# Convolution kernel in DRAM with four channels side by side, and Toeplitz loads cut to the entries that can be nonzero

### Which function is being tuned?

```python
def s4d(x, log_dt, A_re, A_im, C_re, C_im, D_skip):
    Bb, L, D = x.shape
    dt = jnp.exp(log_dt)
    A = A_re + 1j * A_im
    C = C_re + 1j * C_im
    dtA = dt[:, None] * A
    dC = C * (jnp.exp(dtA) - 1.0) / A
    powers = jnp.exp(dtA[:, :, None] * jnp.arange(L))
    K = 2.0 * jnp.einsum('dn,dnl->dl', dC, powers).real
    n = 2 * L
    Kf = jnp.fft.rfft(K, n=n, axis=-1)
    xf = jnp.fft.rfft(x, n=n, axis=1)
    y = jnp.fft.irfft(xf * Kf.T[None], n=n, axis=1)[:, :L]
    return y + x * D_skip
```

### Which lines change?

`kdram` becomes [64 groups][384 taps][4 channels][2 halves], so that one offset holds the four channels of a group, and a run along the taps covers all four. The stores in `KGen` and the order of channels inside its small tables follow from that (`listed`). In SBUF the Toeplitz buffer becomes [column][channel][half]. Of each group only the columns are loaded that some kernel can make nonzero: four DMAs, one for each 32 partitions r, of the columns from 96 - 32 r on. Two are issued by ScalarE's queue and two by SyncE's. The corners that are not loaded are set to zero once, by VectorE, at the start of the stage, and TensorE waits for that. TensorE's matmuls are the same in number and size; they address the new layout.

```diff
-        kdram = nc.dram_tensor("s4_kernel", [D, KROW, 2], F16, kind="Internal").ap()
+        kdram = nc.dram_tensor("s4_kernel", [D // 4, KROW, 4, 2], F16, kind="Internal").ap()
...
+        def listed(t):
+
+            if any(t is v for v in (ARE, AIM, CRE, CIM, LDT)):
+                return t.rearrange("p (e g) -> p g e", e=8)
+            return t.rearrange("p (g e) -> p g e", e=8)
...
-                tt(RE, T2, ARE, ALU.mult)
-                tt(IMC, T2, AIM, ALU.mult)
+                tt(listed(RE), listed(T2), listed(ARE), ALU.mult)
+                tt(listed(IMC), listed(T2), listed(AIM), ALU.mult)
...
             def store(self):
                 act.wait_ge(self.s_st, 1)
-                for half in range(2):
-                    act.dma_start(kdram[half * P:(half + 1) * P, 0:127, :].rearrange("d j c -> d (j c)"),
-                                  self.zero[:, 0:254]).then_inc(self.s_kd, 16)
+                act.dma_start(kdram[:, 0:127].rearrange("g j d c -> g (j d c)"), self.zero[0:D // 4, 0:127 * 8])\
+                    .then_inc(self.s_kd, 16)
                 for e in range(8):
-                    act.dma_start(kdram[:, 127:127 + S, :].rearrange("(g e) (a b) c -> e a g (b c)", e=8, b=16)[e],
-                                  self.kp[16 * e:16 * e + 16].rearrange("p g b c -> p g (b c)")).then_inc(self.s_kd, 16)
+                    act.dma_start(kdram[8 * e:8 * e + 8, 127:127 + S].rearrange("q (a b) d c -> a q (b d c)", b=16),
+                                  self.kp[16 * e:16 * e + 16].rearrange("p q b d c -> p q (b d c)")).then_inc(self.s_kd, 16)
...
-        tz = L0.f16(TR, TG, S, 2)
+        tz = L0.f16(TR, S, TG, 2)
...
-                        src = bass.AP(tensor=kdram.tensor, offset=g * (TG * KROW * 2),
-                                      ap=[[2, P], [KROW * 2, TG], [1, 2 * S]])
-                        act.dma_start(tz[:, par].rearrange("p d l c -> p d (l c)"), src).then_inc(self.s_t[par], 16)
+                        for r in (0, 3):
+                            self.load(act, g, par, r)
+
+            def load(self, eng, g, par, r):
+
+                l0 = 96 - 32 * r
+                src = bass.AP(tensor=kdram.tensor, offset=(g * KROW + 32 * r + l0) * (TG * 2),
+                              ap=[[TG * 2, 32], [1, TG * 2 * (S - l0)]])
+                eng.dma_start(tz[32 * r:32 * r + 32, par, l0:S].rearrange("p l d c -> p (l d c)"), src)\
+                    .then_inc(self.s_t[par], 16)
+
+            def sp_part(self, sp):
+                for s_ in s_end:
+                    sp.wait_ge(s_, self.stage)
+                with sp.Fori(0, D // TG // TR) as i:
+                    for par in range(TR):
+                        g = TR * i + par
+                        sp.wait_ge(self.s_tfree, g + 1)
+                        for r in (1, 2):
+                            self.load(sp, g, par, r)
 
             def pe_part(self):
+                pe.wait_ge(a0.s_z, 2)
                 with pe.Fori(0, D // TG // TR) as i:
                     for par in range(TR):
                         g = TR * i + par
-                        pe.wait_ge(self.s_t[par], 16 * (i + 1))
+                        pe.wait_ge(self.s_t[par], 64 * (i + 1))
...
-                            mm3(o, lambda h: tz[:, par, k, 0:P, h], lambda h: uu(h), True, True)
+                            mm3(o, lambda h: tz[:, par, 0:P, k, h], lambda h: uu(h), True, True)
                             for a_, b_ in ((0, 0), (0, 1), (1, 0)):
-                                m = pe.matmul(o[:, 1::2], tz[:, par, k, P:2 * P, a_], uu(b_, 0, 2), start=False,
+                                m = pe.matmul(o[:, 1::2], tz[:, par, P:2 * P, k, a_], uu(b_, 0, 2), start=False,
                                               stop=True, skip_group_check=True)
...
             def dve_part(self):
+                tz32 = shaped(arena[:, tz0:tz0 + TR * TG * S], (TR, S * TG))
+                for r in range(3):
+                    dve.memset(tz32[32 * r:32 * r + 32, :, 0:(96 - 32 * r) * TG], 0.0)
+                dve.drain().then_inc(a0.s_z, 1)
...
             for step_ in STREAM:
+                if step_ is e0:
+                    cv.sp_part(sp)
```

More of the change, by code:

```diff
@@ L1896, in __init__ @@
                 self.kk = self.e2[:, 128:160, :]
-                self.kp = shaped(self.w.rearrange("p a b -> p (a b)")[:, 0:512].bitcast(F16), (32, 16, 2))
-                self.zero = self.w.rearrange("p a b -> p (a b)")[:, 1024:1280].bitcast(F16)
+                self.kp = shaped(self.w.rearrange("p a b -> p (a b)")[:, 0:512].bitcast(F16), (8, 16, 4, 2))
+                self.zero = self.w.rearrange("p a b -> p (a b)")[:, 1024:1536].bitcast(F16)
                 self.s_d = sem("kgen_dve")
@@ L1926, in act_part @@
                 act.activation(tg[:], sc[:, 0:8], ACT.Tanh)
-                step(T1, LDT, ACT.Tanh, scale=1.0 / 16)
+                step(listed(T1), listed(LDT), ACT.Tanh, scale=1.0 / 16)
                 step(T1, RE, ACT.Tanh, scale=0.5)
@@ L1996, in dve_part @@
                 dve.drain()
-                tt(T1, ARE, ARE, ALU.mult)
-                tt(T2, AIM, AIM, ALU.mult)
+                tt(listed(T1), listed(ARE), listed(ARE), ALU.mult)
+                tt(listed(T2), listed(AIM), listed(AIM), ALU.mult)
                 tt(T1, T1, T2, ALU.add)
@@ L2003, in dve_part @@
                 ts(T1, T1, 2.0, None, ALU.mult, None)
-                tt(T2, T4, ARE, ALU.mult)
-                tt(T3, T5, AIM, ALU.mult)
+                tt(listed(T2), listed(T4), listed(ARE), ALU.mult)
+                tt(listed(T3), listed(T5), listed(AIM), ALU.mult)
                 tt(T2, T2, T3, ALU.add)
                 tt(T2, T2, T1, ALU.mult)
-                tt(T3, T5, ARE, ALU.mult)
-                tt(T6, T4, AIM, ALU.mult)
+                tt(listed(T3), listed(T5), listed(ARE), ALU.mult)
+                tt(listed(T6), listed(T4), listed(AIM), ALU.mult)
                 tt(T3, T3, T6, ALU.subtract)
                 tt(T3, T3, T1, ALU.mult)
-                tt(DCR, CRE, T2, ALU.mult)
-                tt(T6, CIM, T3, ALU.mult)
+                tt(listed(DCR), listed(CRE), listed(T2), ALU.mult)
+                tt(listed(T6), listed(CIM), listed(T3), ALU.mult)
                 tt(DCR, DCR, T6, ALU.subtract)
-                tt(DCI, CRE, T3, ALU.mult)
-                tt(T6, CIM, T2, ALU.mult)
+                tt(listed(DCI), listed(CRE), listed(T3), ALU.mult)
+                tt(listed(T6), listed(CIM), listed(T2), ALU.mult)
                 tt(DCI, DCI, T6, ALU.add)
@@ L2054, in dve_part @@
                 dve.drain()
-                dve.tensor_tensor(self.kk[:, :, 0], self.kk[:, :, 0], dsk[:], ALU.add)
+                k0 = self.kk[:, :, 0].rearrange("p (h l) -> p h l", l=8)
+                dve.tensor_tensor(k0, k0, dsk[:].rearrange("p (l h) -> p h l", h=4), ALU.add)
                 dve.drain()
-                dve.tensor_copy(self.kp[:, :, :, 0], self.kk)
+                kk = self.kk.rearrange("p (q d) b -> p q d b", d=4)
+                hi, lo = (self.kp[:, :, :, :, c].rearrange("p q b d -> p q d b") for c in range(2))
+                dve.tensor_copy(hi, kk)
                 dve.drain()
-                dve.tensor_tensor(self.kp[:, :, :, 1], self.kk, self.kp[:, :, :, 0], ALU.subtract)
+                dve.tensor_tensor(lo, kk, hi, ALU.subtract)
                 dve.drain().then_inc(self.s_st, 1)
@@ L2210, in act_part @@
             def act_part(self):
-                act.wait_ge(kg.s_kd, 160)
+                act.wait_ge(kg.s_kd, 144)
                 act.wait_ge(self.s_z, 1)
@@ L2452, in build @@
         cv = Conv()
+        cv.stage = stage[0]
         prog["dve"].append(cv.dve_part)
@@ L2730, in _ @@
             sp.wait_ge(s_zero, 1)
-            sp.dma_start(dsk[0:P:16, :], a["dskip"]).then_inc(s_const, 16)
+            sp.dma_start(dsk[0:P:16, :].rearrange("p (l h) -> p l h", h=4), a["dskip"].rearrange("l (e h) -> e l h", h=4))\
+                .then_inc(s_const, 16)
             sp.dma_start(b1c[:], a["b1"]).then_inc(s_const, 16)
```

### What did one profiled run look like?

How to read it: one execution, slowest core, us unless ns; L and a number is a source line. 1 busy time by engine, 2 the same in 40 slices (tenths; PEclk the granted TensorE clock), 3 DMA queues, 4 the chain that set the end, 5 groups by cost and what they waited for, 6 DMA issues and landing times.

```text
span 2834.3 us, 50909 instructions
## 1 busy us (share of the span) xinstructions
PE 1946.3 (69%) x17290; PEld 1482.8 (52%) x17290; DVE 1690.6 (60%) x4263; ACT 1179.1 (42%) x2860; POOL 1055.7 (37%) x959
## 2 busy tenths in 40 slices
PE   0235557492499967785699878999659996774384
PEld 0212226361377855563577746677548885552262
DVE  8888753525643447876534367888665545766244
ACT  5212210141365635553456546676433433532141
POOL 4299200000156534551266314554315642322322
PEclk9756665596599978996799989999869997776697
DMA  4156129300488927775588729999748872643361
GB/s 125 24 200 226 48 66 298 110 0 0 144 279 250 269 85 195 205 195 147 188 255 265 218 50 230 224 242 218 178 135 266 259 237 82 157 129 107 93 217 60
DMA packets 423976, 473.37 MB, mean 167 GB/s; under 512 B 289216, under 2 KB 373114, under 8 KB 399260
## 3 DMA queue, kind: packets, MB, share of 16 engines
q1 hardware_dynamic: 352716, 388.42, 45.6%
q0 software_dynamic: 26304, 41.18, 7.3%
q10 hardware_dynamic: 44784, 41.55, 5.1%
HBM read 306.10 MB, written 97.86 MB: 143 GB/s over the span
## 4 chain that ended last, share of the span: by engine, by line
PE 35%; DVE 19%; DMA 13%; issue 10%; ACT 6%; POOL 5%; DVEq 4%; another core or an unknown queue 3%; POOLq 2%; ACTq 1%; PEld 1%; SPq 1%; PEldq 0%
PE ps L194 8%; PE ps L195 7%; PE ps L196 7%; PE ps L1062 6%; DMA residual_rows<-arena 6%; PE ps L1079 3%; DMA arena<-arena 3%; POOL residual_rows L1187 2%; PE ps L297 2%; DMA arena<-normed_rows,arena 2%; DVE bn_stats L238 1%; DVE arena L1768 1%; DMA arena<-s_kernel 1%; ACT arena L1736 1%
## 5 line engine op out<-in xcount | busy, mean ns | idle before, releaser
L1062 PE MATMUL ps<-arena 128*128 128x256 f16 (+2 forms) x3864 | 453.6, 261 | 7.9 <-issue 5.0
L194 PE MATMUL ps<-arena 128*128 128x308 f16 (+6 forms) x1248 | 304.0, 269 | 165.9 <-DMA arena<-arena 34.4
L1130 DVE TENSOR_TENSOR arena<-ps,arena 128x256 f16<-128x256 f32 (+1 forms) x506 | 194.0, 383 | 313.8 <-ACT arena L1108 287.3
L1062 PEld LDWEIGHTS ps<-arena 128*128 128x128 f16 (+1 forms) x3864 | 340.6, 100 | 62.4 <-issue 18.6
L1165 POOL DMA_INDIRECT arena<-normed_rows,arena x117 | 120.1, 1027 | 677.6 <-DVEq L533 528.6
L1079 PE MATMUL ps<-arena 128*128 128x256 f16 (+1 forms) x2574 | 371.8, 275 | 0.1
L2700 POOL TENSOR_SCALAR w_raw<-w_raw 128x1024 f32<-128x1024 f32 (+5 forms) x168 | 167.0, 1050 | 407.1 <-DMA split_experts<-w_staged 329.7
L195 PE MATMUL ps<-arena 128*128 128x308 f16 (+6 forms) x1248 | 303.4, 267 | 0.0
L196 PE MATMUL ps<-arena 128*128 128x308 f16 (+6 forms) x1248 | 302.1, 267 | 0.0
L1079 PEld LDWEIGHTS ps<-arena 128*128 128x128 f16 (+1 forms) x2574 | 241.1, 98 | 38.6 <-DVE arena L1130 4.7
L2706 POOL TENSOR_TENSOR w_staged<-w_raw,w_staged 128x1024 f16<-128x1024 f32 (+3 forms) x136 | 255.3, 1894 | 12.3 <-issue 0.9
(11 more groups left out here) (351 smaller groups left out, 4473.7 us busy)
## 6 DMA issues: line engine op xcount, KB each, us to landing
arena<-split_experts SPq DMA_DIRECT2D x46, 1088.0 KB
arena<-split_experts SPq DMA_DIRECT2D x46, 1028.0 KB
w_raw<-in_we SPq DMA_DIRECT2D x32, 1024.0 KB
split_experts<-w_staged SPq DMA_DIRECT2D x32, 1024.0 KB, 4.6
arena<-s_kernel ACTq DMA_DIRECT2D x64, 512.0 KB, 5.0
arena<-split_experts SPq DMA_DIRECT2D x23, 1408.0 KB
arena<-split_experts SPq DMA_DIRECT2D x23, 768.0 KB
w_raw<-in_we SPq DMA_DIRECT2D x16, 704.0 KB
```

The source lines that it names most:

```text
L194: pe.matmul(out_ap, lhs(0), rhs(0), start=start, stop=False)
L1062: last = pe.matmul(F.up_out(t, j, g), F.wu(k, a_, g, d, j), F.xe[:, k, b_, d * w:(d + 1) * w], start=g == 0 and d == 0 and n == 0, stop=d ...
L1130: dve.tensor_tensor(F.hh[0:m, r, 1, 0:w], hf, F.hh[0:m, r, 0, 0:w], ALU.subtract).then_inc(F.s_h, 1)
```

### What were the times without the change?

| | before |
|---|---|
| median of three runs | 2850.13 us |
| profiled execution, its own time | 2836.14 us |
| its span in the trace | 2834.3 us |
| TensorE, VectorE, ScalarE, GpSimd busy, share of the span | 69%, 60%, 42%, 37% |
| Toeplitz loads, number and size | 64 of 512 KB, issued from 409.7 to 518.1 us |
| queue q10 in the whole span (ScalarE's transfers) | 44784 packets, 41.55 MB |
| convolution, 425 to 500 us: TensorE busy, granted clock, DMA share | 70%, 0.50, 97% to 101% |
| stretch before it, 300 to 400 us: TensorE busy, granted clock, DMA share | 55%, 0.65, 2% |

### What was expected?

The DMA engines, 99.7% busy, bound the convolution stage; afterwards TensorE would, at 1.56 us a group. 64 x (1.74 - 1.56) = 11.5 us plus about 1 us, so 2850.1 - 12.5 gives about 2837 us, range 2812 to 2872.

### What happened to the run time?

Run time went up by 0.87%.

The kernel became slower: 2866.13 us, the median of ten runs (2857.73 to 2876.16), against 2842.15 us for ten runs of the kernel before in the same comparison (the three runs with the median of 2850.13 us are among them). The ratio is 1.0087, with a 95% interval of 1.0064 to 1.011, so between 18 and 31 us were lost. It is estimated from all the runs and so is not exactly the quotient of the two medians; the profiled execution took 2859.34 us, its span is 2857.5 us.

The account below looks back on a forecast made before the run.

Parts of the forecast that it names:

- TensorE then becomes the limit: Convolution stage: with cheaper loads TensorE, not the DMA engines, sets the pace, allowed 1.56 us a group instead of 1.74.
- Its instructions are the same: Convolution stage: TensorE's instructions don't change, at a granted clock of 0.50, so its floor is about 1.54 us a group.
- the strongest way to the other side: Convolution weight loads: columns 16 bytes apart might cost 27 ns more each, 2.2 us a group, 29 us more, 2879 us.
- TensorE has some slack.: Convolution stage: TensorE idle 28.6 us before its groups; one group ran 1.18 us, then 0.36 us gap though data had come.
- At the old rate a group's transfer falls from 1.75 to 1.42 us, and longer runs can only help.: Convolution's Toeplitz loads: 81% of the bytes, in runs of 2.5 to 4 KB instead of 1 KB.
- the stores of the kernel into DRAM: Ahead of the convolution: they end long before the stage; no time was booked for them.
- an earlier first landing: Start of the convolution stage: the first load lands earlier, a gain of about 1 us.
- SyncE's queue: Convolution stage: this queue is idle there, so the loads put on it delay no transfer.
- the zeroing of the unused corners: Start of the convolution stage: it hides behind the first load of 3.8 us.

### Why was the prediction wrong?

The prediction was a gain of 12.5 us, from 2850.1 to 2837 us, range 2812 to 2872. The time, 2866.13 us, lies in the range, but it moved the other way, 24 us over the 2842.15 us of the same comparison. That it lies in the range is luck: the range ended at 2872 us, below the 2879 us at which the prediction itself priced slower weight loads, and its base of 2850.1 us was 8 us above the median of ten runs. Set out from 2842.15 us, the same range ends at 2864 us.

**The main cause.** Each matmul's weights are read from SBUF as 128 columns of 16-bit values. With four channels side by side those columns lie 16 bytes apart; before the change it was 4. A weight load's record went from 105 to 167 ns, TensorE's part of a group of 24 matmuls (four channels) from 1.22 to 1.69 us, and the time from one of the 64 groups to the next from 1.74 to 2.18 us, which is 28.0 us more for the stage, from the first load to the norm behind it (116.8 to 144.8 us). Reading the weights of the changed kernel at a step of 4 bytes again, with its loads untouched (which mixes up the taps but keeps the number and size of the matmuls), brought the stage to 117.7 us and the kernel to 1.0009 of the time before (0.9992 to 1.0026). Reading the weights of the old kernel at 16 bytes, and nothing else, took its stage from 116.8 to 144.1 us and the kernel to 1.0125 (1.0095 to 1.0155). The granted clock was 0.50 in the matmuls of all these stages.

**The step that failed.** "TensorE then becomes the limit" came true for another reason, a slower TensorE and not quicker loads. "Its instructions are the same", from which a floor of 1.54 us a group followed, was the step that failed. The number and size of the matmuls were the same, their addresses were not; TensorE's floor became 2.18 us. The prediction named this as the strongest way to the other side and priced it at 27 ns a load, 2.2 us a group, 29 us; 20 ns, 2.18 us and 28.0 us were measured. That these agree is luck in part, since two errors cancel in the 2.2 us: they are 1.54 + 0.65 us, and 1.71 + 0.47 us was measured (1.71 us with the loads cut to a quarter, below). What was wrong was the weight it was given, a chance of 0.22 for slower: the diff showed for certain that the step grew fourfold, and no row showed that it was free. The Trainium skill, "SBUF — State Buffer", in the note on 16-byte lines, says that at least two hits a line are needed for full bandwidth. The runs nearly agree: at 4 bytes, four columns to a line, the matmuls of a group took 1.22 us, at 8 bytes, two columns to a line, 1.24 us, and at 16 bytes, one column to a line, 1.69 us. The note goes on that a step of 8 16-bit elements is free; here that very step cost 20 ns a load, and the measurement decides.

**"TensorE has some slack."** Even without the slower weights next to nothing was to be had. The prediction saw 28.6 us of idle time before TensorE's groups, took a single gap of 0.36 us for the floor of all, and left the rest to the loads. Every fourth gap, at the turn of the loop, is 0.83 us, and the matmuls of a group take 1.22 us on average and not the 1.18 us of the one group that was read. With the loads of the old kernel cut to a quarter, and their queue 34% busy, the pace fell only from 1.74 to 1.71 us and the stage from 116.8 to 114.0 us. So a queue at 99.7% and an engine that could go at most 2% faster stood side by side, and what the loads could give was 64 x 0.03 = 2 us, or 2.8 us by the stage, where the prediction had 11.5 us.

**"At the old rate a group's transfer falls from 1.75 to 1.42 us, and longer runs can only help."** The rate did not hold. With the weights read at a step of 4 bytes, the four trimmed loads over 32 partitions each, on two queues, moved 242 GB/s at full busy share, so 81% of the bytes again took 1.75 us. With all columns loaded, one load over 128 partitions moved 299 GB/s and four over 32 partitions 232 GB/s, in the same runs of 4 KB: it was the split, not the runs. Whether the narrow loads, the second queue or the number of loads makes the cost was not separated. In the changed kernel this stayed hidden behind the slower TensorE (DMA share 0.71), so it cost nothing there, but it would have taken the whole gain: with the weights at 4 bytes the stage took 117.7 us, against 116.8 us before the change.

**The small terms.** The prediction put the stores of the kernel into DRAM off the path, as they end long before the stage, and that was right; but the arithmetic ahead of them is on it, and had no term. Its last two conversions on VectorE, which now write at a step of 16 bytes, took 1.30 and 2.45 us instead of 0.45 and 0.73, and the convolution began 2.9 us later in the two traces, of which part is the scatter of single executions. About 1 us was booked for an earlier first landing and did not come: TensorE's first matmul started 4.45 us behind the first load (412.6 to 417.05 us), before the change 4.05 us (409.7 to 413.75 us). SyncE's queue, as predicted, held no transfer that could be delayed, and the zeroing of the unused corners (about 3 us on VectorE) ran beside the first load.

### What carries over to other kernels?

When a layout is changed for the sake of a DMA, read the diff for who else walks that buffer, and price the new step of each reader before the transfer; here the weights' step outweighed all else. A queue at 99.7% shows only that it is busy: halve its bytes in an experiment, or count all gaps of the engine behind it over a whole turn of the loop, before a gain is booked. In these runs a layout with two 16-bit weight columns in every 16 bytes (a step of 8) kept most of the weight load's speed.

### What did the runs show of the hardware that was not expected?

- Weight loads of 128 columns of 16-bit values, by column step at a granted clock of 0.50: 4 bytes 105 ns, 8 bytes 116 to 132 ns, 16 bytes 167 ns by the records; in the pace of matmuls 1.22, 1.24 and 1.69 us for 24 of them.
- Four loads over 32 partitions each, two on either queue, moved 232 GB/s with the queues over 100% busy; one load over 128 partitions, 299 GB/s at 95%.
- One load over 128 partitions moved the same 299 GB/s in runs of 4 KB as in runs of 1 KB, at a busy share of 95% instead of 99.7%. In both the pace, 1.75 and 1.74 us a group, lay close to TensorE's own 1.71 us, so what the longer runs are worth by themselves was not measured.
- VectorE's 16-bit outputs at a step of 16 bytes instead of 4 took about three times as long: 1.30 us for a cast of 512 elements instead of 0.45, 2.45 us for a subtraction instead of 0.73. The subtraction also reads one input at that step, and the order of the walk changed with it, so what the step alone costs was not separated.
- Between two groups of matmuls, where the program has a drain and two waits, TensorE stood idle 0.36 us at the least, and about 0.83 us at the turn of the loop of four groups, at a granted clock of 0.50 and whatever the loads brought.
